# A transformer block on one core: the FFN's loop over pairs of chunks written out in the program

## The diff under test

The loop of the program becomes a loop of Python: the same steps are called for chunks 2 to 13 with plain numbers, in both FFN stages and on all five engines. Addresses and semaphore values are then constants, and the code of twelve chunks stands where that of two stood.

```diff
--- before.py
+++ after.py
@@ -110,8 +110,7 @@
         if not started:
             step(0, 0, True, False)
         step(1, 1, False, False)
-        with eng.Fori(1, NCH // 2 - 1) as k:
-            c2 = eng.snap(k * 2)
+        for c2 in range(2, NCH - 2, 2):
             step(c2, 0, False, False)
             step(c2 + 1, 1, False, False)
         step(NCH - 2, 0, False, False)
```

## The computation

```python
x = x + 0.5 * _L0_ffn_ref(_layernorm(x, axis=-1), L0_ffn_w_gate, L0_ffn_w_up, L0_ffn_w_down)
x = x + _L0_attn_ref(_layernorm(x, axis=-1), L0_attn_wq, L0_attn_wk, L0_attn_wv, L0_attn_wo, L0_attn_head_dirs, L0_attn_scale)
x = x + 0.5 * _L0_ffn_ref(_layernorm(x, axis=-1), L0_ffn_w_gate, L0_ffn_w_up, L0_ffn_w_down)
...
gate = jnp.einsum('bsd,hd->bsh', x, wg)
up = jnp.einsum('bsd,hd->bsh', x, wu)
h = jax.nn.silu(gate) * up
return jnp.einsum('bsh,dh->bsd', h, wd)
```

## Where the time went without the edit

| | us |
|---|---|
| median of 3 runs | 1786.74 |
| lowest, highest | 1781.88, 1790.09 |
| the profiled execution: its own time | 1802.57 |
| the profiled execution: span | 1800.8 |
| TensorE busy | 1630.5 (91%) |
| VectorE, ScalarE, GpSimd busy | 1206.3, 1024.0, 427.6 |
| first FFN stage | from 0 to about 313 |
| attention stage | to about 1486 |
| second FFN stage | to the end |

### One profiled run, no edit

How to read it: one execution, slowest core, us unless ns; L and a number is a source line. 1 busy time by engine, 2 the same in 40 slices (tenths; PEclk the granted TensorE clock), 3 DMA queues, 4 the chain that set the end, 5 groups by cost and what they waited for, 6 DMA issues and landing times. The chain is left out here.

```text
span 1800.8 us, 37764 instructions
## 1 busy us (share of the span) xinstructions
PE 1630.5 (91%) x12418; PEld 942.9 (52%) x12418; DVE 1206.3 (67%) x2701; ACT 1024.0 (57%) x2032; POOL 427.6 (24%) x656
## 2 busy tenths in 40 slices
PE   5999999459999989989989989989998887999998
PEld 4888888314444334334334334334343236888887
DVE  5565654378888878778878768777877725655553
ACT  4444443137767757657757757757766655434343
POOL 3454544311101101101101011111010003544443
PEclk9999999659999989889989989989999898999999
DMA  7000000400200200100200200200200001101011
GB/s 240 1 0 0 0 0 1 139 13 18 61 14 21 58 14 21 58 14 8 71 14 8 63 19 11 58 20 11 62 22 11 5 1 54 36 23 35 23 35 36
DMA packets 46949, 58.46 MB, mean 32 GB/s; under 512 B 6112, under 2 KB 33504, under 8 KB 46816
## 3 DMA queue, kind: packets, MB, share of 16 engines
q1 hardware_dynamic: 46816, 56.51, 10.2%
HBM read 30.53 MB, written 25.17 MB: 31 GB/s over the span
## 5 line engine op out<-in xcount | busy, mean ns | idle before, releaser
L1045 ACT ACTIVATE at_probs<-at_banks 128x512 f32<-128x512 f32 (+1 forms) x1280 | 635.7, 560 | 350.2 <-PE at_banks L1233 269.2
L1149 DVE TENSOR_REDUCE at_maxima<-at_banks 128x1 f32<-128x512 f32 (+3 forms) x1024 | 532.7, 581 | 162.9 <-PE at_banks L1233 121.2
L1225 PE MATMUL at_banks<-at_q_rows,at_k_rows 30*128 30x512 bf16 (+3 forms) x1536 | 322.2, 343 | 62.8 <-issue 33.3
L1225 PE MATMUL at_banks<-at_k_rows,at_q_rows 27*128 27x512 bf16 (+3 forms) x1536 | 331.5, 348 | 25.7 <-DMA at_q_rows<-q_rows_dram 16.2
L1252 PE MATMUL at_o_ps<-at_probs,at_v_aug 128*32 128x512 f32 (+3 forms) x3072 | 338.3, 530 | 8.7 <-ACT at_probs L1045 5.6
L390 PE MATMUL ffn_gate_up<-ffn_x_hi,ffn_w_hi 128*128 128x512 f32 x768 | 307.5, 400 | 19.5 <-DVE ffn_x_lo L274 11.8
L181 POOL TENSOR_TENSOR ffn_h_lo<-ffn_h_sb,ffn_h_hi 128x512 fp32r<-128x512 f32 x192 | 247.2, 1295 | 261.1 <-ACT ffn_h_hi L210 223.5
L390 PE MATMUL ffn_gate_up<-ffn_x_lo,ffn_w_hi 128*128 128x512 f32 x768 | 304.1, 396 | 0.0
L291 DVE TENSOR_TENSOR ffn_h_sb<-ffn_act_sb,ffn_gate_up 128x512 f32<-128x512 f32 x192 | 131.5, 686 | 237.4 <-PE ffn_gate_up L390 135.2
L217 ACT ACTIVATE ffn_act_sb<-ffn_gate_up 128x512 f32<-128x512 f32 x192 | 115.1, 600 | 308.0 <-PE ffn_gate_up L390 302.7
L1225 PEld LDWEIGHTS at_banks<-at_q_rows,at_k_rows 30*128 30x128 bf16 x1536 | 83.9, 92 | 379.7 <-issue 134.3
(11 more groups left out here) (84 smaller groups left out, 1490.4 us busy)
## 6 DMA issues: line engine op xcount, KB each, us to landing
x<-x_in SPq DMA_DIRECT2D x16, 512.0 KB, 4.6
at_k_rows<-k_rows_dram SPq DMA_DIRECT2D x32, 256.0 KB, 2.8
at_q_rows<-q_rows_dram SPq DMA_DIRECT2D x64, 128.0 KB, 2.1
out<-x SPq DMA_DIRECT2D x16, 512.0 KB, 2.9
q_rows_dram<-at_qk_parts SPq DMA_DIRECT2D x72, 96.0 KB, 2.4
k_rows_dram<-at_qk_parts SPq DMA_DIRECT2D x72, 96.0 KB, 2.4
at_q_rows<-at_max_t SPq DMA_DIRECT2D x256, 3.0 KB
ffn_w_f<-w_gate SPq DMA_DIRECT2D x2, 768.0 KB, 5.2
```

The costliest lines, as they stand in the source:

```text
L1045: nc.scalar.activation(probs[:, (g * NE + u) % PROBS, j, 0:n], banks[:, used[0], 0:n], ACT.Exp).then_inc(exp_done, 1)
L1149: last = nc.vector.tensor_reduce(out, banks[:, used[0], o:o + n], AX_X, ALU.max)
L1225: last = nc.tensor.matmul(banks[:, n, o:o + width], stationary, moving, start=(k == 0), stop=(k == len(pieces) - 1 and not masks))
```

## Forecast, written ahead of the run

TensorE, busy 91% of the 1800.8 us span, was taken as the bound. FFN boundaries 3.8 us plus the attention loop's moved code 10.5 us made 14.3 us; with the profile-to-median difference carried over, 1772 us, range 1761 to 1785 us.

## Timing with the edit

Run time went down by 0.58%.

| | before | changed |
|---|---|---|
| median of 22 runs each, us | 1787.17 (1776.65 to 1801.28) | 1779.54 (1762.23 to 1790.54) |
| ratio | | 0.9942, 95% interval 0.9919 to 0.9966 |
| span and granted clock of the profiled execution | 1800.8 us, 0.942 | 1777.0 us, 0.954 |

The ratio is a gain of 10.4 us, the medians differ by 7.6 us. The ratio leaves out the two executions of the changed kernel that lie over 1.5% above its fastest; by the means of all 22 it is 0.9950. So the change gains 6 to 10 us, about half a per cent: at the limit of what one measurement tells from nothing, and the two together place it on the faster side.

A forecast was written before the change was run, and what follows sets the result against it.

The forecast's parts named there:

- FFN boundaries, 3.8 us: At FFN chunk ends in both stages, constants remove register waits on VectorE and TensorE, gaining 3.8 us.
- No branch saving, no late code in the FFN: In the FFN stages, dropping the loop branch gains nothing and fetching the written-out code beside matmuls costs nothing.
- (c): Rival: written-out FFN code arrives late, about 17 packets each stopping TensorE 3.5 us, giving 1843 us; chance 0.05.
- (d): Rival: FFN waits were hidden, so no FFN gain; 1776 us with the attention's part, 1787 without; chance 0.08.
- One working behind this term: For TensorE's code, 106 packets carried at least 2 x 12,418 instructions, so at least 234 per packet.
- The 256 that I took: TensorE's code: instructions assumed per fetched packet, at 64 bytes each.
- The head's place, 36 instructions: TensorE's attention loop start moves 36 instructions ahead of a code block's end, so 36 to 41 run before the second fetch.
- the 18 to 25 us that were to show it: Sign of being right: TensorE's issue idle at the attention loop's jumps falls from 33.3 us to this.
- Rival (a): The attention loop start's place does not matter or the stall moves without gain: 3.8 us alone, 1783 us; chance 0.22.
- Its price, 10.5 us: At five attention jumps, 14 matmuls run before the second fetch's stall, gaining 2.1 us each; bounds 5.5 and 17.5 us.
- (b): Rival: at attention jumps the whole second wait and the half clock go, 38 us, 1749 us; chance 0.13, parts included.
- The other engines' code at nothing: Code of engines besides TensorE shifts too; none fetches at the attention jumps now, so costed at nothing.

The follow-up runs named there:

- change, head put back (FFN alone): The change plus 18 never-executed matmuls, returning TensorE's attention loop start to 3 instructions ahead of a code block's end: 0.9989 of before, 1786.08 us.
- before, head moved (head alone): Kernel before, FFN loops kept, plus 110 never-executed matmuls; TensorE's attention loop starts 39 instructions ahead of a code block's end: 0.9945, 1776.34 us.
- change, head behind a block's beginning: The change plus 23 never-executed matmuls; TensorE's attention loop starts some 7 instructions behind a code block's beginning: 0.9912 and 0.9915 of before.
- change, head in mid-block: The change plus 88 never-executed matmuls; TensorE's attention loop starts 119 instructions ahead of a code block's end: 0.9866 of before, 1761.97 us.
- change, ScalarE's code moved: The change plus 16 tiny ScalarE copies at the first FFN stage's start, shifting ScalarE's attention loop to 256 instructions, not 240: 0.9952 of before.
- its two waits as split: Kernel before, second FFN stage's loop written out on VectorE alone, then TensorE alone: 18.10 and 18.16 us per chunk against 18.23 us.
- the 8 packets of stage two above: Kernel before, second FFN stage's loop written out on TensorE alone: 13 TensorE code packets from 1500 us against 5; single time 1795.10 us.

## Afterwards

### Why the prediction was right, and which term was not

1772 us was forecast, within 1761 to 1785; the median is 1779.5 us. Faster by over 0.5% had 0.69: the ratios say 0.58% and 0.33%, on both sides of that limit. The sign holds, and so does the mechanism of the idle; the price of one term was off, and that the sum still came out near the median is in part luck: that term's idle was too small and its worth in time too high.

To separate the terms from the clock, I take from each execution its mean granted clock, and from that the time at half clock, 2 x (1 - clock) x span. Two executions of the change: 0.962 of 1760.4 us gives 133.8 us, 0.948 of 1783.2 us gives 185.5 us; their times, 1762.23 and 1784.98 us, differ by 0.44 us for each microsecond of it. Straight lines of time against half clock through the 168 executions of nine kernels that the ratios use, with a level of its own for each kernel and one slope for all, have a slope of 0.40 and leave a scatter of 1.8 us. The difference of two levels is what two kernels differ by at equal half clock; what a kernel does to its half clock is not in it, and stands in the last column. Against before, with 95% intervals:

| kernel | us | time at half clock (before 171), us |
|---|---|---|
| the change | -9.6 ± 0.8 | 172 |
| change, head put back (FFN alone) | -4.8 ± 1.2 | 176 |
| before, head moved (head alone) | -5.1 ± 1.2 | 157 |
| change, head behind a block's beginning | -13.5 ± 1.0 | 165 |
| change, head in mid-block | -17.8 ± 1.7 | 152 |
| change, ScalarE's code moved | -8.4 ± 1.2 | 170 |
| change, attention written out | -22.8 ± 2.0 | 116 |
| before, attention written out | -20.9 ± 2.0 | 114 |

**FFN boundaries, 3.8 us: right.** 3.8 us in the stretches, 4.8 ± 1.2 us here, and by its two waits as split: VectorE's and TensorE's.

**No branch saving, no late code in the FFN: right.** The page has 119 packets of queue 8 where the earlier trace rows has 106, so 13 more and not some 17; from the start of a chunk's last matmul to that of the next chunk's first it is 0.54 us (0.53 in stage two) in all chunks from 1 to 14, with a packet beside it or not. Rivals (c) and (d) fall. One working behind this term does not hold: the 106 packets did not carry all 2 x 12,418 instructions, since each FFN loop ran its six passes from one load (no packet of code from 80 to 270 us, nor from 1575 to 1755 us in stage two). Without the 2,080 matmuls of the later passes and their weight loads, the bound is 195 instructions to a packet, not 234. The 256 that I took is borne out by the moved heads: 36 instructions undo the move, and 256 - 36 make it; the 8 packets of stage two above, 260 instructions each, agree.

**The head's place, 36 instructions: right.** The starts in the earlier trace rows are those of slices of 0.25 us. In slices of 0.05 us the first two packets of the first jump stand at 641.50 and 642.45 us, and the last matmul ends at 642.44 us: the one lies ahead of the gap, the other in it. At the second jump the two stand at 784.85 and 788.35 us, the last matmul ending at 784.34 us. The block's end lies where counted, and both kernels with moved heads follow it. The issue idle left, 15.3 + 2.8 = 18.1 us, is at the lower end of the 18 to 25 us that were to show it. Rival (a) falls by the table: 9.6 us against 4.8 us with the head put back.

**Its price, 10.5 us: the step that failed.** "I take the time of the 14 matmuls, 2.1 us". In idle it was too small: 3.0 us per jump, 15.2 in all. In time, at equal half clock, it was too large: 5.1 ± 1.2 us in the kernel before, and 4.9 ± 1.3 us in the change against its head put back. The ratios alone do not show this: before with its head moved gained 9.8 us (4.6 to 15), but it also had 14 us less at half clock. In the change, whose half clock is that of before, its two ratios less 3.8 us leave 6.6 and 2.1 us for the head.

What I missed is where the idle lay. Before, the matmuls resumed 3.55 us into the half-clock stretch at the first jump (649.65 against 646.10) and 4.96 us at the second. The sum over the five stretches of 10.2 us at 0.50, with the busy time of PE:

```profile
sum 51.00, PE 31.39 PEld 9.99 DVE 20.39 ACT 19.67 POOL 4.18; mean PE 6.28 PEld 2.00 DVE 4.08 ACT 3.93 POOL 0.84
```

So 51.00 - 31.39 = 19.6 us of the idle lay in them; in the change 1.9 us of the first wait are left there, and the second wait's 2.8. The idle ahead of these stretches is as long as ever, 33.3 - 19.6 = 13.7 us and 15.3 - 1.9 = 13.4 us. So the time freed lies at the lower level, and if a microsecond does half its work there, 15.2 us are worth 7.6 us; that is an estimate, and the slope of 0.40 speaks for it. The rest of the way to 5.1 us is partly the load waits late in the passes, before and in the change:

```profile
PE at_banks L1225 <- DMA at_q_rows<-q_rows_dram: 3.2, 3, 1.2
```

```profile
PE at_banks L1224 <- DMA at_q_rows<-q_rows_dram: 4.5, 5, 1.0
```

I have not shown the remainder, 1.2 us, which is no more than the interval. The five passes of the two profiles agree: they fell from 701.8 to 684.4 us, and their time at half clock by the trace from 95.6 to 68.3 us, which at 0.40 is 10.9 of the 17.4 us and leaves 6.5 us.

I had written that an idle shortened might bring the clock back (b). In the profile it did so in part: a wait of 3 us is left and a stretch at half clock still follows each jump, but behind three of the five it is 6.8 us long and not 10.2, 41 us in all against 51. At the first jump:

```profile
645.90:652.70 6.80, 6.05 (x38) 1.75 (x36) 3.55 (x8) 3.45 (x7) 0.00 (x0) 0.50 0.18 62
```

Over the executions nothing is left of it: the time at half clock is 172 us in the mean against 171. If these profiles are typical, it returned elsewhere; where is not shown.

**The other engines' code at nothing: right in price, wrong in fact.** ScalarE does fetch now, in every pass, and the kernel without these fetches is no faster.

What stays open: why kernels that have the same idle differ in half clock (172 us in the change, 157 in the kernel before with its head moved; behind the jumps their profiles have 41 and 34 us of it), why the head behind a block's beginning gains 4 us over the change at equal idle, and where the 8 us of the head in mid-block come from, of which less issue idle (1.8 us) and no load waits in the passes (4.5 us) make 6.3 us at most.

### What to carry to other kernels

Before costing a removed wait, look at the granted clock of the stretch that it lies in: idle inside a half-clock stretch can be worth half or less (here 15.2 us of idle were 5.1 us of time), and removing the cause of the stretch, here the jump itself, can be worth more than the idle that one sees (36 us for 18 us of idle). A change to one loop moves all the code behind it, so read the first microseconds behind every later jump, count where its target stands in its block, and keep a target far enough ahead of the block's end that the next fetch can land first (39 instructions were too few here, 119 were enough). Writing out a loop whose jump back is followed by a fetch, the attention's, brought 1779.5 to 1743.3 us; the FFN's loops, in whose passes no packet of code moves from 80 to 270 us and from 1575 to 1755 us, gave back only their register waits, 3.8 us.

### What the runs showed that I had not expected

Code that never runs can be worth 10 us: 220 instructions in a branch not taken made 0.9945, 176 more in the change moved 0.9967 to 0.9866. Where one more packet starts just before the jump, the wait behind it is some 0.6 us longer. And ScalarE's loop of 300 instructions stays loaded at one place (no packet of queue 14 in the passes) and is fetched anew in each pass 16 instructions away from it (27 packets), at no cost in time that the measurements show.
